# Query projection with seven products for eight, and keys and values projected ahead, in a fused cross-attention and feed-forward kernel

**Profile.** How to read it: one execution, slowest core, us unless ns; L and a number is a source line. 1 busy time by engine, 2 the same in 40 slices (tenths; PEclk the granted TensorE clock), 3 DMA queues, 4 the chain that set the end, 5 groups by cost and what they waited for, 6 DMA issues and landing times.

```text
span 639.0 us, 9504 instructions
## 1 busy us (share of the span) xinstructions
PE 626.2 (98%) x3366; PEld 536.6 (84%) x3366; DVE 313.8 (49%) x566; ACT 312.8 (49%) x911; POOL 144.5 (23%) x120
## 2 busy tenths in 40 slices
PE   7889999999999999999999999999999999999997
PEld 7768888888888888888888888888888888888886
DVE  4945444434444445434444434444444345468874
ACT  4556544635346554635436554644535444645432
POOL 2565201321004210411004220411004200342121
PEclk9979999999999999999999999999999899999999
DMA  8510310012000310022000310031000200110001
GB/s 274 188 51 7 123 53 1 1 52 70 29 2 16 127 37 0 0 76 72 0 0 16 131 33 0 16 112 55 0 0 17 83 0 2 55 28 18 34 33 50
DMA packets 15672, 29.75 MB, mean 47 GB/s; under 512 B 2320, under 2 KB 2320, under 8 KB 15520
## 3 DMA queue, kind: packets, MB, share of 16 engines
q1 hardware_dynamic: 15648, 29.43, 14.2%
HBM read 27.32 MB, written 2.10 MB: 46 GB/s over the span
## 4 chain that ended last, share of the span: by engine, by line
PE 93%; DVE 4%; SPq 1%; DMA 1%; issue 1%; ACT 1%; POOL 0%; DVEq 0%
PE out_ps L1011 27%; PE job_ps L928 13%; PE job_ps L930 13%; PE job_ps L929 13%; PE score_ps L983 9%; PE pt_ps L990 4%; PE att_ps L930 2%; PE att_ps L928 2%; PE att_ps L929 2%; PE job_ps L1118 2%; DVE norm_x L720 2%; PE out_ps L1099 1%; PE job_ps L1125 1%; DVE stats L708 1%; DMA y<-in_x 1%
## 5 line engine op out<-in xcount | busy, mean ns | idle before, releaser
L928 PE MATMUL job_ps<-xn_hi,wq_hi 128*128 128x512 f32 x256 | 107.5, 420 | 0.0
L930 PE MATMUL job_ps<-xn_hi,wq_lo 128*128 128x512 f32 x256 | 101.4, 396 | 0.0
L929 PE MATMUL job_ps<-xn_lo,wq_hi 128*128 128x512 f32 x256 | 101.0, 394 | 0.0
L1011 PE MATMUL out_ps<-wo_hi,ot_hi 128*128 128x512 f32 x256 | 100.3, 392 | 0.0
L1011 PE MATMUL out_ps<-wo_hi,ot_lo 128*128 128x512 f32 x256 | 99.7, 389 | 0.0
L1011 PE MATMUL out_ps<-wo_lo,ot_hi 128*128 128x512 f32 x256 | 99.6, 389 | 0.0
L509 ACT ACTIVATE prob<-score_ps,neg_max 128x128 f32<-128x128 f32 x256 | 90.3, 372 | 3.4 <-DVE neg_max L736 3.2
L349 POOL TENSOR_TENSOR wo_lo<-raw_o,wo_hi 128x512 fp32r<-128x512 f32 x32 | 40.3, 1290 | 223.5 <-ACT wo_hi L444 223.5
L516 ACT ACTIVATE pt_hi<-pt_ps 128x512 fp32r<-128x512 f32 x64 | 38.3, 599 | 95.5 <-PE pt_ps L990 95.3
L754 DVE SCALAR_TENSOR_TENSOR ot_lo<-att_ps,bias_v,ot_hi 128x512 fp32r<-128x512 f32 x64 | 48.0, 750 | 73.9 <-ACT ot_hi L520 73.8
L349 POOL TENSOR_TENSOR wq_lo<-raw_q,wq_hi 128x512 fp32r<-128x512 f32 x32 | 46.9, 1468 | 164.2 <-ACT wq_hi L444 164.2
(11 more groups left out here) (130 smaller groups left out, 1042.1 us busy)
## 6 DMA issues: line engine op xcount, KB each, us to landing
raw_q<-in_wq SPq DMA_DIRECT2D x32, 256.0 KB, 2.6
raw_o<-in_wo SPq DMA_DIRECT2D x32, 256.0 KB, 4.6
q_t<-in_ctx_t SPq DMA_DIRECT2D x8, 256.0 KB, 5.1
raw_k<-in_wk SPq DMA_DIRECT2D x8, 256.0 KB, 2.9
out_x<-y SPq DMA_DIRECT2D x8, 256.0 KB, 2.0
raw_v<-in_wv SPq DMA_DIRECT2D x3, 512.0 KB, 3.6
y<-in_x SPq DMA_DIRECT2D x2, 512.0 KB, 5.9
y<-in_x SPq DMA_DIRECT2D x1, 1024.0 KB, 9.0
```

The lines of the kernel that those rows point to most:

```text
L928: nc.tensor.matmul(dst, s_hi, m_hi, start=(i == 0), stop=False)
L929: nc.tensor.matmul(dst, s_hi, m_lo, start=False, stop=False)
L930: ins = nc.tensor.matmul(dst, s_lo, m_hi, start=False, stop=(i == n - 1))
L1011: ins = nc.tensor.matmul(out_ps[:, par, :], s[:, par, cols], m[:, h, :], start=(h == 0 and i == 0), stop=(h == H - 1 and i == 2))
```

**Timings so far.**

- time, median of 3 runs: 638.91 us (635.87 to 641.07)
- span of the profiled execution: 639.0 us
- busy: PE, PEld: 626.2 us (98%), 536.6 us (84%)
- busy: DVE, ACT, POOL: 313.8 us (49%), 312.8 us (49%), 144.5 us (23%)
- PE in 70 to 550 us: busy 480.0 of 480 us, 2575 matmul records
- PE idle in 0 to 30, 30 to 70 and 615 to 639 us: 6.4, 2.4 and 3.6 us
- DMA: 29.75 MB, 15672 packets

**Reference program.**

```python
def xattn(query, kv, Wq, bq, Wkv, bkv, Wo, bo):          # 2-D weights: 512 x 4096, 512 x 2048, 4096 x 512
    q = (query @ Wq + bq).reshape(B, L, 8, 4, 128)
    k_, v_ = jnp.split(kv @ Wkv + bkv, 2, axis=-1)
    k, v = k_.reshape(B, Lk, 8, 128), v_.reshape(B, Lk, 8, 128)
    scores = jnp.einsum('blkgd,bmkd->bkglm', q, k) / sqrt(128)
    o = jnp.einsum('bkglm,bmkd->blkgd', softmax(scores), v).reshape(B, L, 4096)
    return o @ Wo + bo

x = x + xattn(layernorm(x), ctx_4096, Wq, bq, Wkv, bkv, Wo, bo)
x = x + ffn(layernorm(x), ...)     # 512 x 512 base weight, and 4 low-rank experts mixed by a softmax gate
```

**Change tried.** The query projection of two heads is written as a 2 x 2 block product (token halves x halves of the 512 inputs x two heads) and done by Strassen's scheme in Winograd's form: seven products of 6 matmuls (2 blocks of 128 inputs, three matmuls each) instead of eight. GpSimd forms the sums of the weight blocks, VectorE those of the inputs (once), and products 1, 6, 7, 4 accumulate in one PSUM bank and 2, and 5, 3, in another, with the partial results read out on the way by ScalarE (`store_qx`) and VectorE (`store_qy`). All keys and values are projected before the attention, values for four heads at a time (512 columns), and stored to DRAM through two staging buffers; each group's keys and values are loaded back into double buffers. The products of group g+1 stand in the slots of group g, two in each of six slots and one in each of two; those of group 0 in eight slots ahead of the first unit. The loop is gone: all slots are written out. Scores and the output projection have one PSUM bank instead of two.

```diff
+JOBS = ([("v", b) for b in range(B)] + [("k", n) for n in range(G)]
+        + [("v", B + b) for b in range(B)] + [("k", G + n) for n in range(G)])
+PRODUCTS = [("a", 1), ("a", 2), ("a", 6), ("b", 1), ("a", 7), ("b", 2), ("a", 4), ("b", 6),
+            ("a", 5), ("b", 7), ("b", 4), ("a", 3), ("b", 5), ("b", 3)]
+SLOTS = [0, 0, 1, 1, 2, 2, 3, 3, 4, 4, 5, 5, 6, 7]
+RING = 7
...
-        score_ps = ps("score_ps", [P, 2, H * P])
+        score_ps = ps("score_ps", [P, H * P])
...
-        job_ps = ps("job_ps", [P, 2, HID])
-        out_ps = ps("out_ps", [P, 2, HID])
+        out_ps = ps("out_ps", [P, HID])
+        qx_ps = ps("qx_ps", [P, 2, HALF])
+        qy_ps = ps("qy_ps", [P, 2, HALF])
+        job_ps = [score_ps[:, :], pt_ps[:, :], att_ps[:, :], out_ps[:, :]]
...
+            def spill_v(m):
+                s, b = divmod(m, B)
+                where = slice(H * s, H * s + H)
+                sp.wait_ge(vhi_stored, m + 1)
+                sp.dma_start(vhi_kept[where, :, b, :].rearrange("g p n -> p g n"),
+                             vst_hi[:, m % 2, :].bitcast(F32).rearrange("p (g n) -> p g n", g=H)
+                             ).then_inc(vhi_spilled[m % 2], 16)
+                sp.wait_ge(vlo_stored, m + 1)
+                sp.dma_start(vlo_kept[where, :, b, :].rearrange("g p n -> p g n"),
+                             vst_lo[:, m % 2, :].bitcast(F32).rearrange("p (g n) -> p g n", g=H)
+                             ).then_inc(vlo_spilled[m % 2], 16)
...
+                sp.dma_start(k_t[:, g % 2, :], k_kept[g, :, :]).then_inc(k_in[g % 2], 16)
...
+                sp.dma_start(v_hi[:, g % 2, :, :].bitcast(F32), vhi_kept[g, :, :, :]).then_inc(v_in[g % 2], 16)
+                sp.dma_start(v_lo[:, g % 2, :, :].bitcast(F32), vlo_kept[g, :, :, :]).then_inc(v_in[g % 2], 16)
...
+            def sums(g, pair):
...
+                nc.gpsimd.tensor_tensor(s[0], two[:, 0:2, :], two[:, 2:4, :], ALU.add).then_inc(sum_step, 1)
+                minus(s[2], one[:, 0:2, :], two[:, 0:2, :]).then_inc(sum_step, 1)
+                pool.wait_ge(sum_step, at + 1)
+                minus(s[1], s[0], one[:, 0:2, :]).then_inc(sum_step, 1)
+                pool.wait_ge(sum_step, at + 3)
+                minus(s[3], one[:, 2:4, :], s[1]).then_inc(sum_step, 1)
...
+            def store_v(m):
+                act.wait_ge(v_done, m + 1)
+                if m >= 2:
+                    act.wait_ge(vhi_spilled[m % 2], 16 * (m // 2))
+                    act.wait_ge(vlo_stored, m - 1)
+                copy(vst_hi[:, m % 2, :], job_ps[JOB_AT[("v", m)] % 4]).then_inc(vhi_stored, 1)
...
+            def store_qy(g, i):
...
+                dve.wait_ge(q_done, NQ * g + i + 1)
+                dve.wait_ge(qx_stored, x_count(g, pair, read))
+                if prod == 2 and g:
+                    dve.wait_ge(scored, B * (g - 1) + 4)
+                nc.vector.scalar_tensor_tensor(dst, qy_ps[:, k, :], SCALE, other, ALU.mult,
+                                               ALU.add).then_inc(qy_stored, 1)
...
-            def job_q(bank, p, n):
-
-                h, half = n % H, (n // H) % 2
-                pe.wait_ge(lo_done["q"], 8 * p + H * (n // B) + h + 1)
-                cols = slice(half * HALF, (half + 1) * HALF)
-                three(job_ps[:, bank, :], [(wq_hi[:, h, c, :], wq_lo[:, h, c, :], xn_hi[:, c, cols],
-                                            xn_lo[:, c, cols]) for c in range(C)]).then_inc(job_done["q"], 1)
...
+            def product(g, i):
+
+                pair, prod = PRODUCTS[i]
+                k, n = PAIR[pair], NQ * g + i
+                pe.wait_ge(wq_lo_done, n + 1)
...
+                bank = qx_ps[:, k, :] if prod in SUM_X else qy_ps[:, k, :]
+                s, blk = n % RING, X_BLOCK[prod]
+                three(bank, [(wq_hi[:, s, c, :], wq_lo[:, s, c, :], xn_hi[:, blk, c, :], xn_lo[:, blk, c, :])
+                             for c in range(2)], start=prod in (1, 2, 5), onto=prod in (6, 7, 4, 3)).then_inc(q_done, 1)
...
+            for u in ALL_SLOTS:
+                turn, mix = ffn_batches(u)
+                if unit(u + 2):
+                    scores(u + 2)
+                if unit(u + 1):
+                    turn_probs(u + 1)
...
+                for g, i in slot_products(u):
+                    product(g, i)
+                if unit(u + 1):
+                    attend(u + 1)
...
+                if unit(u):
+                    project(u)
```

More of the change, by code:

```diff
@@ L31 @@
 UNITS = G * B
-PAIRS = G // 2
-PU = 2 * B
 HALF = B // 2 * P
@@ new lines @@
+JOB_AT = {job: n for n, job in enumerate(JOBS)}
+ROWS = [0, 4, 1, 5, 2, 6, 3, 7]
+PRODUCTS = [("a", 1), ("a", 2), ("a", 6), ("b", 1), ("a", 7), ("b", 2), ("a", 4), ("b", 6),
+            ("a", 5), ("b", 7), ("b", 4), ("a", 3), ("b", 5), ("b", 3)]
+SLOTS = [0, 0, 1, 1, 2, 2, 3, 3, 4, 4, 5, 5, 6, 7]
+NQ = len(PRODUCTS)
+RING = 7
+PAIR = {"a": 0, "b": 1}
+SUM_X = (1, 6, 7, 4)
+X_ORDER = [k for k in PRODUCTS if k[1] in SUM_X]
+Y_ORDER = [k for k in PRODUCTS if k[1] not in SUM_X]
+X_BLOCK = {1: 0, 2: 1, 3: 2, 5: 3, 6: 4, 7: 5, 4: 6}
@@ L181, in build @@
-        x2_lo = [xn_lo[:, :, i * P:(i + 1) * P] for i in range(2)]
-        score_ps = ps("score_ps", [P, 2, H * P])
+        with ExitStack() as early:
+            ctx_raw = sb("ctx_raw", [P, B, C, P], within=early)
+        raw_q = sb("raw_q", [P, H, C, P])
+        sum_q = sb("sum_q", [P, 2, 4, 2, P])
+        with ExitStack() as first:
+            ctx_hi = sb("ctx_hi", [P, C, B * P], F32R, first)
+            ctx_lo = sb("ctx_lo", [P, C, B * P], F32R, first)
+            wv_hi = sb("wv_hi", [P, C, HID], F32R, first)
+            wv_lo = sb("wv_lo", [P, C, HID], F32R, first)
+            raw_v = sb("raw_v", [P, C, HID], within=first)
+            vst_hi = sb("vst_hi", [P, 2, HID], F32R, first)
+            vst_lo = sb("vst_lo", [P, 2, HID], F32R, first)
+            wk_hi = sb("wk_hi", [P, 2, C, P], F32R, first)
+            wk_lo = sb("wk_lo", [P, 2, C, P], F32R, first)
+            raw_k = sb("raw_k", [P, 2, C, P], within=first)
+            kst = sb("kst", [P, 2, HALF], within=first)
+            norm_x = sb("norm_x", [P, 2, HID], within=first)
+            xt = sb("xt", [P, 2, C, P], within=first)
+            xt_sum = sb("xt_sum", [P, 4, 2, P], within=first)
+            bo_all = sb("bo_all", [P, HID], within=first)
@@ L202, in build @@
[L202 to L210, removed]
@@ L326, in _ @@
-            over_pairs(sp, loads)
-            sp.wait_ge(lo_done["k"], G)
+            load_wk(1)
+            for j in range(4):
+                load_x(j)
+            spill_v(0)
+            spill_v(1)
+            for j in range(4, B):
+                load_x(j)
+            sp.dma_start(bo_all[:, :], bo.to_broadcast([P, HID])).then_inc(bo_in, 16)
+            for m in range(2, B):
+                spill_v(m)
+            sp.wait_ge(wv_lo_first, 2)
+            load_v(1, 0)
+            load_v(1, 1)
@@ new lines, in _ @@
+            for m in range(G):
+                if m % 2 == 0:
+                    load_wk(m // 2 + 2)
+                spill_k(m)
+            sp.wait_ge(ctx_lo_late, 4)
+            for h in range(H):
+                load_q(0, h)
+            for m in range(B, 2 * B):
+                spill_v(m)
+            sp.wait_ge(v_done, 2 * B)
+            for h in range(H):
+                load_o(0, h)
+            for m in range(G, 2 * G):
+                if m % 2 == 0 and m // 2 + 2 < G:
+                    load_wk(m // 2 + 2)
+                spill_k(m)
@@ new lines, in _ @@
+            sp.wait_ge(k_done, 2 * G)
+            load_kv(0)
+            load_q(1, 0)
+            load_q(1, 1)
+            load_q(1, 2)
+            load_q(1, 3)
+            load_kv(1)
+            for h in range(H):
+                load_o(1, h)
+            for g in range(1, G):
+                if g + 1 < G:
+                    for h in range(H):
+                        load_q(g + 1, h)
+                    load_kv(g + 1)
+                    for h in range(H):
+                        load_o(g + 1, h)
@@ new lines, in sums @@
+            def sums(g, pair):
+                i = PAIR[pair]
+                one, two = raw_q[:, 2 * i, :, :], raw_q[:, 2 * i + 1, :, :]
+                s = [sum_q[:, i, k, :, :] for k in range(4)]
+                at = 8 * g + 4 * i
+                for h in range(2):
+                    pool.wait_ge(rawq_in[2 * i + h], 16 * (g + 1))
+                if g:
+                    pool.wait_ge(wq_lo_done, NQ * (g - 1) + PRODUCTS.index((pair, 3)) + 1)
+                nc.gpsimd.tensor_tensor(s[0], two[:, 0:2, :], two[:, 2:4, :], ALU.add).then_inc(sum_step, 1)
[4 more added lines that the diff above has]
+                minus(s[3], one[:, 2:4, :], s[1]).then_inc(sum_step, 1)
@@ new lines, in low_o @@
+            def low_o(g, h):
+                pool.wait_ge(wo_hi_done, H * g + h + 1)
+                minus(wo_lo[:, h, :], raw_o[:, h, :], wo_hi[:, h, :].bitcast(F32)).then_inc(wo_lo_done, 1)
```

(307 more changed lines are left out.)

1060 lines of the change are left out of this document (380 added, 680 removed).

**Estimate beforehand.** TensorE, through the distance between matmul starts, was taken to bound the kernel: 639 - 24 = 615 us, plus estimates of 2, 4, 3 and 3 us less 2 at the end, gave 625 us, between 612 and 641.

**Effect.** New time over old: 1.023, so slower.

The changed kernel takes 652.55 us (651.83 to 652.88, four runs) where the kernel before took 637.55 us beside it: 1.023 of the time before, 95% interval 1.0199 to 1.0261. It is slower by 2.3%, and the forecast was 625 us.

The account below looks back on a forecast made before the run.

Parts of the forecast that it names:

- TensorE bounds the slots, and seven products for eight take 22 us off them: In slots after the first 70 us TensorE never idles; 84 query matmuls per group instead of 96 save 22 us.
- The old time less the saved matmuls (22 us of queries and 2 of values), 639 - 24 = 615 us, carries over, and about 10 us of estimates come back: Whole kernel: fewer query and value matmuls give 615 us; keys, scores, attention and output projection keep theirs; estimated costs give 625.
- The stores of values cost 4 us, and 40 us at worst, because value jobs wait for them: Value jobs of 2.7 us, two staging buffers: some wait, 4 us; if stores land serially, 16 jobs lose 40, about 655 us.
- The larger load of the first value weights costs 2 us: At the start, the first value matmuls need 1 MB of weights instead of 512 KB: 2 us more.
- The first group's products lose 3 us: Ahead of attention, 14 products run alone, so GpSimd's conversions and first loads of kept keys briefly set the pace: 3 us.
- Slots with one product lose 0.2 us each: In two slots of eight, attention begins 1.4 us sooner, with probabilities' low half ready 1.2 us before use: about 0.2 us each.
- The end, freed of two query jobs, gives 2 us back: In the last slots, the end without two query jobs returns 2 us, against the one-product and empty slots' costs.
- VectorE and ScalarE have room, being under half busy: Both engines, each under half busy, can take the combining additions of the seven-product scheme; no cost was named for this.

**Why the prediction was wrong.**

The main cause: with all keys and values projected first, TensorE had nothing but key jobs (a key projection of 12 matmuls each) and transposes of x to do between 31 and 82 us, and the engines that feed it there could not keep up. It stood still for 19.6 us, and after that ran part of its matmuls at half clock. With x's low parts made by VectorE instead of GpSimd and the conversion of the second half's value weights moved back behind that of the third group's key weights, the kernel took 634.65 us instead of 652.55. With the matmuls that pick the experts' weights, and their conversions, moved ahead of the attention in slot 56 as well, it took 630.42 us, 1.2% less than the kernel before. These are the three edits named below.

- *TensorE bounds the slots, and seven products for eight take 22 us off them: right.* With the 96 saved matmuls put back the kernel took 22.8 us more (653.18 against 630.42 us, both with the three edits).
- *The old time less the saved matmuls (22 us of queries and 2 of values), 639 - 24 = 615 us, carries over, and about 10 us of estimates come back: this step failed.* It took the distance of matmuls for the whole price of the moved key and value jobs, and put the preparation of keys and x beside them at nothing; the runs showed 19.6 us of waits and 4 to 5 us at half clock there. Before, most of these jobs stood in slots, between other matmuls, and what prepared them had a slot or more of time. After, they stand next to each other, and the preparation of eight key jobs and of four pairs of x rows has to fit in the 25 us that their matmuls take. The prediction followed the weights of the first value job and of the first products, not x: each pair of its rows is transposed, summed, and split into two parts through one staging buffer, 4.25 us on GpSimd alone, where VectorE had made these low parts before, with 4.60 us of weights for later jobs in the same queue. With x's low parts on VectorE alone the kernel took 638.88 us, with the weights out of the way alone 643.0.
- *The stores of values cost 4 us, and 40 us at worst, because value jobs wait for them: wrong in the place, and the worst case did not come.* Half of the stores landed within 2.7 us of their issue, and no value job waited for one. But beside the first loads single stores took over 5 us, ScalarE waited 5.2 us for one, and the second value weights, behind the last store in SyncE's order, began to load only at 35.1 us, 4 us after the first half's value matmuls had ended. That delay is part of the long wait for x; no run separates it.
- *The larger load of the first value weights costs 2 us: about right.* The first value matmul started at 8.1 instead of 7.2 us, and one wait of 0.7 us followed in its job.
- *The first group's products lose 3 us: somewhat too low.* Three waits of 0.9, 1.9 and 0.7 us lie between the last key job and the first projection, and the granted clock of that stretch was 0.95.
- *Slots with one product lose 0.2 us each: about right.* They took 6.4 to 6.5 us, where a slot of two products, 7.52 us, less a product's 1.36 would be 6.16.
- *The end, freed of two query jobs, gives 2 us back: wrong, it took 4.5 us more.* Two query jobs and a key job (2.7 us each) left the slots after slot 55. Where they had stood, waits for the probabilities' low part appear (1.4 and 2.2 us); the experts' matmuls, which had run in an earlier slot, come on top, VectorE holds slot 56's sum, and all behind it, back while it waits 6.0 us for their conversion, and part of the next projection ran at half clock. With these matmuls in slot 56's gap and their conversions ahead of its later work the kernel took 645.69 us instead of 652.55. That the old jobs had hidden the waits is read from the two traces; no run puts them back.
- *VectorE and ScalarE have room, being under half busy: right for the slots, of no use ahead of them.* In 31 to 82 us VectorE worked 13.6 us of 51 and was late all the same, since its steps there waited for GpSimd (up to 16.6 us) and ScalarE (up to 9.3 us).

The three edits together took 22.1 us off, where the gains of the first two (17.9 us) and of the third (6.9) add up to 24.8; the rest of the difference to the forecast, 5 us, was not traced to single causes. In that kernel TensorE still stands idle for 13.6 us ahead of the first sum into y, where it did for 8.8 us before.

**What to carry to other kernels.**

When work is moved from between other matmuls to a block of its own, price the block by its slowest feeder: list, for each engine in its program order, what one step of the block asks of it, and compare with the matmuls of that step. A conversion for a later stage in the front of an in-order queue costs every engine behind it; look for the place in the order where nobody waits. And jobs that are taken out of a slot may have been hiding a wait, so a removed job is worth its matmuls only where no wait lies hidden behind it.

**What the runs showed of the hardware.**

Here VectorE slows down beside GpSimd when both inputs of its instruction lie in SBUF. In the kernel with x's low parts on VectorE and the weights behind, VectorE's timeline has the same two subtractions of 128 x 256, once alone, and again while GpSimd adds the output bias to y; GpSimd's eight additions there, and in the changed kernel, where VectorE ran only a few short instructions with an input in PSUM beside them, follow.

```profile
41.68 0.76 DVE L765 TENSOR_TENSOR xt_sum<-xt 128x256 f32<-128x256 f32 x2 [0.36 <-ACT xt L524]
...
64.58 2.89 DVE L765 TENSOR_TENSOR xt_sum<-xt 128x256 f32<-128x256 f32 x2 [1.28 <-ACT xt L524]
```

```profile
56.15 12.46 POOL L429 TENSOR_TENSOR y<-y,bo_all 128x512 f32<-128x512 f32 x8
```

```profile
84.94 10.05 POOL L429 TENSOR_TENSOR y<-y,bo_all 128x512 f32<-128x512 f32 x8
```

VectorE's pair takes 2.89 us instead of 0.76, GpSimd's eight 12.46 instead of 10.05. The Trainium skill, "SBUF — State Buffer", section "Who interferes with whom", says that an instruction of VectorE with two SBUF inputs contends with one of GpSimd that reads SBUF; the trace agrees. So work moved from GpSimd to VectorE is not free while GpSimd is busy: with only x's low parts moved to VectorE, which took 13.7 us off, the same pair took 2.85 us beside GpSimd.
